# Layers two and three of a recommendation kernel moved into the next slot, and picks set one by one between layer items

### Which function is being tuned?

```python
e = jnp.stack([tbl_0[ids[:, 0]], tbl_1[ids[:, 1]],
...
], axis=1)                                             # (2048, 26, 128)
combined = jnp.concatenate([dense[:, None, :], e], axis=1)
interactions = jnp.einsum('bfd,bgd->bfg', combined, combined)
z = jnp.concatenate([dense, interactions[:, _IU0, _IU1]], axis=1)
h = jnp.concatenate([z, dense], axis=1)                # (2048, 607)
h = jnp.maximum(h @ W_top1 + b_top1, 0.0)              # 607 -> 512
h = jnp.maximum(h @ W_top2 + b_top2, 0.0)              # 512 -> 256
y = h @ W_top3                                         # 256 -> 1
```

### Which lines change?

The picks of a chunk are split 22 and 22 between its odd and its even slot, where they were split 14 and 30. The odd slot keeps the first layer alone, and the second and third layers of the same chunk go to the even slot behind it. In both slots picks and layer items are merged one by one, where they stood in blocks of three to four picks, or in the even slot in one run of 26. At the end of the kernel, the third layer of the tile before the last stands behind the last tile's sums, where it stood ahead of them. One wait of the last tile's second layer is taken apart to fit that.

```diff
--- before.py
+++ after.py
@@ -76,7 +76,7 @@
 SPANS = [(c * CHUNK, CHUNK) for c in range(CHUNKS - 1)] + [((TILES - 2 + j) * TILE, TILE) for j in range(2)]
 LAST_Q = len(SPANS) - 2
 SCRATCH_DMAS = 2 * MEMBERS
-ODD_PICKS = 14
+ODD_PICKS = 22
 L1_ITEMS = [(acc, k) for acc, k in MLP_ITEMS if acc < H1_TILES]
 L2_ITEMS = [(acc, k) for acc, k in MLP_ITEMS if H1_TILES <= acc < ACCS - 1]
 L3_ITEMS = [(acc, k) for acc, k in MLP_ITEMS if acc == ACCS - 1]
@@ -114,21 +114,23 @@
 def filler(t):
 
     gram = [("gram", t - 1, b) for b in range(GRAM_BATCHES)]
+
     if t % 2 == 0:
         picks = [("pick", t // 2, n) for n in range(ODD_PICKS, PICKS)]
-        return picks[:4] + gram + picks[4:]
+        if t < 4:
+            return picks[:3] + gram + picks[3:]
+        _, two, three = layers((t - 4) // 2)
+        return picks[:3] + gram + merge(picks[3:15], two + three) + picks[15:]
     c = (t + 1) // 2
     picks = [("pick", c, n) for n in range(ODD_PICKS)] if c < CHUNKS else []
     if t == 1:
         return picks[:2] + gram + picks[2:]
     q = (t - 3) // 2
-    one, two, three = layers(q)
+    one, two, _ = layers(q)
     split = [("pairs", q, k) for k in range(PAIR_TILES)]
     if t == TILES - 1:
         return split + gram + one + two
-    half = len(one) // 2
-    return (picks[:2] + split + gram + picks[2:4] + one[:half] + picks[4:7] + one[half:] + picks[7:10] + two
-            + picks[10:] + three)
+    return picks[:3] + split + gram + merge(picks[3:], one)
 
 
 def schedule():
@@ -157,11 +159,11 @@
     out += [("gram", TILES - 1, b) for b in range(GRAM_BATCHES)] + [("write",)]
     one, two, three = layers(LAST_Q)
     out += layers(LAST_Q - 1)[2] + [("pairs", LAST_Q, k) for k in range(PAIR_TILES)] + one
-    out += [("dense",)] + two + three
+    out += [("dense",)] + two
 
     for k in range(PAIR_TILES):
         out += [("pairs", LAST_Q + 1, k), ("sums", k)]
-    return out + sum(layers(LAST_Q + 1)[1:], [])
+    return out + three + sum(layers(LAST_Q + 1)[1:], [])
 
 
 def one_hots_at(event):
@@ -517,6 +519,8 @@
                     if acc == H1_TILES:
                         pe.wait_ge(act_taken, 2)
                         pe.wait_ge(dve_taken, 2)
+                        pe.wait_ge(mid_taken, ACCS)
+                    elif acc == H1_TILES + 1:
                         pe.wait_ge(mid_taken, 1 + ACCS)
                     elif acc == ACCS - 1:
                         pe.wait_ge(act_taken, 3)
```

### What does the profiler show before the change?

How to read it: one execution, slowest core, us unless ns; L and a number is a source line. 1 busy time by engine, 2 the same in 40 slices (tenths; PEclk the granted TensorE clock), 3 DMA queues, 4 the chain that set the end, 5 groups by cost and what they waited for, 6 DMA issues and landing times.

```text
span 388.3 us, 9759 instructions
## 1 busy us (share of the span) xinstructions
PE 352.4 (91%) x4144; PEld 328.0 (84%) x4144; DVE 226.3 (58%) x432; ACT 137.5 (35%) x302; POOL 264.8 (68%) x276
## 2 busy tenths in 40 slices
PE   0568857999999999999999999999979999988987
PEld 0568757998989998999899998999879998977886
DVE  2697955594359735793559535963558535920221
ACT  3244222423342434343442435243432435243201
POOL 6788777777777777777777777777777777770000
PEclk9998996999999999999999999999998999999986
DMA  7899332865337462969266724755285832634300
GB/s 182 258 321 242 119 124 67 104 171 108 113 78 179 128 114 66 152 157 109 62 139 161 123 80 76 193 119 106 66 161 143 96 83 64 161 98 85 48 22 0
DMA packets 63365, 47.35 MB, mean 122 GB/s; under 512 B 41733, under 2 KB 57317, under 8 KB 63322
## 3 DMA queue, kind: packets, MB, share of 16 engines
q1 hardware_dynamic: 52360, 28.52, 37.0%
q0 software_dynamic: 8704, 17.84, 16.7%
q10 hardware_dynamic: 2258, 0.37, 0.6%
HBM read 39.33 MB, written 7.36 MB: 120 GB/s over the span
## 4 chain that ended last, share of the span: by engine, by line
PE 81%; SPq 5%; DMA 4%; issue 4%; DVE 3%; ACT 2%
PE turn_ps L481 36%; PE mlp_ps L532 22%; PE gram_ps L464 14%; PE unit_ps L447 8%; DMA stage<-tbl 2%; SPq L338 2%; SPq L295 1%; DVE one_hot L691 1%; DVE halves L700 1%; DMA raw_pairs<-gram_scratch 1%; DMA gram_scratch<-stage 1%; SPq L291 1%; ACT halves L653 1%; PE turn_ps L551 1%; PE unit_ps L551 0%
## 5 line engine op out<-in xcount | busy, mean ns | idle before, releaser
L434 POOL DMA_INDIRECT rows<-tbl,index x272 | 264.6, 973 | 84.9 <-issue 81.1
L694 DVE TENSOR_TENSOR one_hot<-ids_sb,row_bank 128x512 fp32r<-128x512 int32 (+1 forms) x308 | 171.5, 622 | 102.3 <-PE turn_ps L481 101.7
L481 PE MATMUL turn_ps<-one_hot,halves 128*128 128x256 f32 x1248 | 182.9, 300 | 15.5 <-issue 8.9
L481 PEld LDWEIGHTS turn_ps<-one_hot,halves 128*128 128x128 f32 x1248 | 165.5, 196 | 21.1 <-issue 9.7
L582 ACT COPY emb<-unit_ps 128x384 f32<-128x384 f32 (+1 forms) x80 | 45.8, 573 | 52.2 <-PE unit_ps L447 50.2
L464 PE MATMUL gram_ps<-emb 128*54 128x54 f32 x2048 | 58.5, 214 | 2.3 <-ACT emb L582 0.9
L464 PEld LDWEIGHTS gram_ps<-emb 128*54 128x54 f32 x2048 | 54.2, 130 | 7.5 <-issue 3.3
L447 PE MATMUL unit_ps<-eye_sb,rows 128*128 128x128 f32 x272 | 45.1, 282 | 12.5 <-DMA rows<-tbl,index 12.5
L615 ACT COPY emb<-turn_ps 128x256 f32<-128x256 f32 (+1 forms) x80 | 25.9, 383 | 63.4 <-PE turn_ps L481 63.4
L532 PE MATMUL mlp_ps<-pairs,wp 117*128 117x256 f32 (+1 forms) x288 | 47.2, 303 | 0.9 <-DVE pairs L719 0.9
L447 PEld LDWEIGHTS unit_ps<-eye_sb,rows 128*128 128x128 f32 x272 | 31.9, 143 | 16.9 <-issue 15.1
(11 more groups left out here) (37 smaller groups left out, 59.4 us busy)
## 6 DMA issues: line engine op xcount, KB each, us to landing
ids_sb<-picked_ids SPq DMA_DIRECT2D x32, 256.0 KB, 8.2
gram_scratch<-stage SPq DMA_DIRECT2D x28, 182.2 KB
rows<-tbl,index POOLq DMA_INDIRECT x272
stage<-tbl SPq DMA_DIRECT2D x6, 512.0 KB, 8.7
raw_pairs<-gram_scratch SPq DMA_DIRECT2D x21, 117.0 KB
emb<-tbl SPq DMA_DIRECT2D x2, 640.0 KB, 10.6
gram_scratch<-stage SPq DMA_DIRECT2D x28, 42.2 KB
x_tile<-x_t SPq DMA_DIRECT2D x16, 64.0 KB
```

Source lines behind the costliest of these rows:

```text
L434: nc.gpsimd.indirect_dma_start(out=rows[:, n % ROW_SLOTS, a, :], out_offset=None, in_=tables[f], in_offset=bass.IndirectOffsetOnAxis(ap=in ...
L481: last = nc.tensor.matmul(turn_ps[(NT * c + turn) % 2][:, a * CHUNK:(a + 1) * CHUNK], halves[:, half, at:at + DIM], one_hot[:, (PICKS * c ...
L694: nc.vector.tensor_tensor(one_hot[:, i % RING, 0:size], ids_sb[:, slot, 0:size], row_ps[:, at:at + 1].broadcast_to([P, size]), ALU.is_equa ...
```

### What were the times without the change?

| | before |
|---|---|
| median of 3 runs | 387.64 us (387.39 to 388.36) |
| profiled execution, its own time | 390.14 us |
| profiled execution, span | 388.3 us |
| TensorE matmul busy | 352.4 us, 91% |
| TensorE weight load busy | 328.0 us, 84% |
| VectorE busy | 226.3 us, 58% |
| ScalarE busy | 137.5 us, 35% |
| GpSimd busy | 264.8 us, 68% |
| picks (L481) in the chain that ended last | 36% |
| layers (L532) in that chain | 22% |
| gram (L464) in that chain | 14% |

### What was expected?

TensorE was taken to set the middle's time, paced by VectorE in part of each even slot. From 387.6 us, less 3.6 (even slots), plus 0.5 (alternation), less 0.2 (end), it predicted 384.3 us, range 381.3 to 387.5.

### Faster or slower?

The kernel now needs 0.7% less time.

| | before | after |
|---|---|---|
| median | 388.14 us (385.02 to 392.48, 20 runs) | 384.56 us (381.11 to 387.75, 20 runs) |
| ratio to before | | 0.993 (0.9903 to 0.9957) |
| profiled execution, its own time | 390.14 us | 384.75 us |
| profiled execution, span | 388.3 us | 382.9 us |

What follows compares the result with a forecast made beforehand.

Steps and rivals of the forecast that it cites:

- main term: Six even slots with layers: 0.6 us less hidden wait of TensorE for VectorE's one-hots in each, 3.6 us in all.
- finer alternation: Picks and layer items merged one by one in the slots: may cost TensorE 0.5 us over the kernel.
- the end of the kernel: Third layer (0.61 us) and its copy (0.28 us) leave the path ahead of the last tile's pairs: net 0.2 us less.
- the amount that is paid back behind the sums: Behind the last tile's sums the third layer takes about 1.2 us at half clock, where TensorE waits 0.49 us anyway.
- The reading of the wide picks: Even slots: matmuls run 10 to 25 ns late behind VectorE's one-hots, 1.0 to 1.2 us of hidden wait per slot.
- the other side of the forecast: Single picks between layer items in six chunks cost TensorE 7.8 us against 3.8 gained: 391.6 us; chance of slower 0.14.

Runs made afterwards that it cites:

- run 10: The text given names no run 10, so no change, kernel or time can be stated for it.

### Why the total came out right and its main term did not

The forecast was 384.3 us, with 3.6 us from six even slots in which VectorE paces TensorE's picks, 0.5 us taken back for finer alternation, and 0.2 us from the end of the kernel. Measured were 384.56 us against 388.14 us, a ratio of 0.993 (0.9903 to 0.9957). The size and the sign are as forecast. The sum is not: the large term gave a small part of what I had put down, and two others that I had small or not at all made up for it. That the total fits is luck.

**What the gain is.** It has two parts. With the reordered end alone the kernel has a ratio of 0.9933 (0.9886 to 0.998) to the one before, with the regrouped slots alone 0.9952 (0.9908 to 0.9995); together they are more than the 0.993 of the whole change, within the intervals. In the two profiled executions, 5.4 us apart, the end, from the last gram on, gives 2.0 us (29.1 to 27.0 us), and slots 11 and 12 give 3.3 us (46.1 to 42.8 us). All else together is about even.

**The end: direction right, size too small.** I had counted 0.2 us. The path from the second layer's last matmul to the first matmul on the last pairs fell from 1.86 to 0.89 us, both in the changed kernel and with the end alone. That is the 0.9 us of the third layer and its copy that I had put down. What failed is the amount that is paid back behind the sums: I had the third layer cost 1.2 us there at half the clock, less the 0.49 us of a pause. In the changed kernel the group that holds it took 0.56 us more than the same group without it (4.33 against 3.77 us, both mostly at half clock), and the pause of 0.49 us is gone. And the clock is not fixed there, which I had left out: the sums took 5.61 us in place of 6.62. So the 2.0 us are 1.0 us ahead of the sums, 1.0 us in them, and about nothing behind them.

The clock in this stretch has one of two levels, 1.2 or 2.4 GHz. Before, TensorE paused twice within two microseconds ahead of the last sums (0.45 and 0.83 us) and then worked at 1.2 GHz for 10.2 us; all four kernels that were profiled with the old end show these 10.2 us. With the new end TensorE pauses once (0.9 us), and the lower level lasted 6.8 us in two kernels and did not come at all in two others, whose end took 23.8 us each. At full clock the third layer and the last tile's second layer take 2.53 us together; in the changed kernel, mostly at half clock, they took 4.33 us. The Trainium skill, TensorE: Matmul & The Clock Gate, section HAM oscillation — how this bites in real kernels, says that waits of TensorE bring its clock down and cost time beyond their own length. These traces agree, with 0.50 granted behind the two pauses in four of four and behind the one pause in two of four; but the waits in the page's example are of several microseconds, and here pauses of under 1 us went ahead of the fall.

The executions say the same. Of the 18 after the change that the ratio counts, seven had a mean clock of 0.986 or 0.987 and took 381.1 to 382.5 us, five of 0.968 or 0.969 and took 385.6 to 386.3 us. Of 34 of the kernel before, two were at 0.987 or above. By the mean clock, the average is 16.5 us at half clock after and 19.9 us before (25 executions); half of the difference, 1.7 us, is an estimate of the time that it costs TensorE. With the end alone changed the average was 18.0 us, with the slots alone 20.7 us, which points to the end, but nine and ten executions do not settle it.

**The even slots: the wait was there, and the new order took back what its removal gave.** The reading of the wide picks was right. With VectorE's one-hots cut short in the old kernel, each even slot took 16.67 in place of 17.79 us, so 1.1 us were hidden there. The step that failed is that the change gives back 0.6 us of them in each of six slots: slots 5 to 10 took 125.5 us before and 125.3 us after, 0.1 us a pair. In slots 5 and 6, where nothing else disturbs, the sum can be told. VectorE's part fell from 1.1 to 0.4 us, since with the one-hots cut short the old kernel lost 1.1 us of this pair and the new one 0.4 us. What is left is the seven short picks at the end of the even slot and the three that follow, which VectorE paces again, 16 weight loads in 2.31 us (144 ns each). So 0.7 us were won from VectorE, a little more than forecast. But 0.6 us were lost to a term that the forecast had at 0.5 us for the whole kernel, TensorE's new order: with VectorE out of the way the pair takes 41.3 us in the new order and 40.6 us in the old. Of these, 0.33 us is a pause ahead of the third layer, which stands one pick behind the second and waits for ScalarE's relu; the trace of the changed kernel has four such waits recorded. Another 0.2 us is a wait in the gram for ScalarE's copy that stands only in the kernel with cut one-hots, so in the changed kernel itself the split may rather be 0.5 us won and 0.4 us lost. The rest is open.

From slot 8 on the gathers are a second limit. GpSimd issues one in 1.25 us, 34 of them or 42.5 us for a pair of slots, at the same pace in both kernels; a pair of slots that takes TensorE less than that uses up some of the lead that the gathers have. The landings of the third group of gathers of each tile, by their semaphore records, and TensorE's start on it (us from the last issue to the landing, us from the landing to TensorE's start):

```
tile       8          9          10         11         12         13
before  1.5, 7.9   8.8, 1.6   1.7, 7.1   2.0, 7.8   6.5, 4.6   1.4, 11.6
after   7.8, 0.0   9.0, 0.0   6.9, 0.1   8.3, 0.0   7.2, 0.0   8.0, 0.0
```

After the change TensorE starts on this group within 0.1 us of its landing, six times in a row. The time that it is seen to wait there is small:

```profile
225.43 0.31 PEld L449 LDWEIGHTS unit_ps<-eye_sb,rows 128*128 128x128 f32 x3 [0.28 <-DMA rows<-tbl,index]
...
267.49 0.31 PEld L449 LDWEIGHTS unit_ps<-eye_sb,rows 128*128 128x128 f32 x3 [0.15 <-DMA rows<-tbl,index]
...
287.62 0.31 PEld L449 LDWEIGHTS unit_ps<-eye_sb,rows 128*128 128x128 f32 x3 [0.89 <-DMA rows<-tbl,index]
```

So the waits for gathers took 1.3 us of the changed kernel, 0.3 us of it in slots 5 to 10, and are not why the 3.6 us did not come. They are why more could hardly have come from slot 8 on: in slots 7 and 8 the cut one-hots gave the new kernel less than 0.1 us (41.65 to 41.59 us), with 0.5 and 0.2 us of waiting for gathers in their place. On the last group of the last tile TensorE started 4.7 us after its landing before the change, and 0.6 us after it with the change. The forecast left the gathers out, since the rows before show TensorE waiting for one only at the start.

**Alternation: no cost and no gain to be seen.** I had taken back 0.5 us for single picks between layer items, and the other side of the forecast, 391.6 us, put 7.8 us on them. A pick and a second-layer item take 0.90 us together merged; with the same slots in blocks the kernel took 384.93 us (ratio 0.9854, 0.9765 to 0.9943, against 0.993 merged). That rules out 7.8 us, which are 2%, and leaves 0.5 us either way undecided.

**Slots 11 and 12: a term that I had not seen.** TensorE stood still for 2.69 us in the middle of a pick whose one-hot was long ready, in the kernel before and in two others with its slots; all four kernels with the old slots took 44.1 to 47.1 us here, the four with the new ones 42.5 to 42.8. Behind the stall the clock was at half for 3.4 us in the kernel before, which by half of that length costs up to 1.7 us more; in the changed kernel it stayed at full here. Together that is about the 4.2 us by which the pair stands above its neighbours. A packet of 16 KB of TensorE's instruction queue started at 287.0 us, 0.3 us after TensorE's last weight load had ended and 20 us after the packet before it; TensorE went on at 289.3. A longer stall of the same kind, 6.4 us near 54 us, stands behind the same weight load, the 344th, in seven kernels with differing orders, and 256 instructions later when some 240 are added at the start. With these added, the stall at 287 us was gone. So such a stall hangs on the place in the instruction stream. The Trainium skill, Runtime: NRT & Kernel Launch, section Instruction fetch mechanics, says that each engine gets its instructions in blocks of 16 KiB, or 256 instructions, over a DMA queue of its own; the packets here are of 16384 bytes, and the stall moved by 256 instructions, which agrees. It calls the cost of crossing a block mostly hidden; of the 33 packets of the kernel before, two went with stalls that were not, of 6.4 and 2.69 us.

But without the stall the old kernel waited 2.11 us for a gather at the same moment and took 1.0053 (1.0003 to 1.0103) of its time. Both fall into a burst on the DMA engines in the first half of the even slot (their busy share is at 0.9 or more from 282 to 288 us, in windows of 2 us), and the gather landed 10 us after its issue. That the burst also held back the packet of instructions is not shown: around the stall near 54 us the share was 0.2 to 0.7 in such windows until its packet came at 58.0 us. Both stalls stand a few microseconds behind a gram, where TensorE takes 128 weight loads and as many matmuls in about 4 us; no run separates that from the burst. Why the new slots lose less here than the old ones is not shown either. The changed kernel waited 0.9 us for the same gather, which landed at 287.6 us, and a packet of instructions had come at 279.0 us, ahead of the burst. In the changed kernel with cut one-hots, which has used up the lead sooner, a wait of 4.3 us for a gather came one slot later.

**Slots 3 and 4: a small loss, not foreseen.** They take 1.0 us more (43.7 against 42.7 us; over all profiled kernels 42.5 to 43.6 us with the old slots, 43.6 to 44.2 with the new). Slot 2 has no layers yet and lost eight picks, so it is shorter (14.6 in place of 17.8 us), and the next gram waits 1.2 us for ScalarE's copy, which waits for the scratch of the chunk before. The kernels with the new slots all show it, with 1.2 to 2.0 us on ScalarE's copy; of the others one does, with 1.0 us.

### What carries over to other kernels?

Before counting a hidden wait as gain, price the order that is to remove it, and look at the second constraint. Here VectorE held 1.1 us of each even slot; about 0.7 us of it went, the new order took up to 0.6 us back, and behind both stood gathers that landed 7 to 9 us after their issue. Take the lead of a transfer from its landing in the busiest stretch, not from its issue. And at the end of a kernel, an item moved behind a wait can be worth more than its own length: here one pause of TensorE in place of two went with 0 to 6.8 us at the lower clock in place of 10.2 us.

### What did the runs show of the hardware that I had not expected?

- TensorE can stop in the middle of four matmuls of one pick, with all data there, for 2.7 us, and for 6.4 us near 54 us of the same kernel, until 2.3 us after a 16 KB packet of its instruction queue starts. The first stall stands behind the 344th weight load in seven kernels, whatever the order of work; some 240 instructions more at the start moved it to behind the 472nd, 256 instructions later, and removed the second.
- The third group of gathers of a tile lands 1.4 to 2.0 us after its issue in quiet stretches, and 6.5 to 9.0 us after it in others (tiles 8 to 13, before and after). The mean busy share of the DMA engines over the slow ones lies anywhere between 0.4 and 1.0, so the share alone does not tell the delay.
- The changed kernel spends between 10 and 25 us at the lower clock from one execution to the next (mean clock 0.987 to 0.968), and its time follows: 381.1 to 382.5 us at one end, 385.6 to 386.3 us at the other.
